# Masking the product of B and C ahead of the gather, and moving two additions to quarters without a split

## What was changed

In quarters 5 to 8 VectorE masks the product of B and C before it gathers a product with the output weights, not after. `slices` moves from quarter 5, ahead of the gather, to quarter 7, behind it. The eight additions of the group before, in quarters 17 to 24 until now, stand in 17 to 22, 24 and 25: quarter 23, which has a split of output weights, has none. The other engines' streams are the same.

```diff
+ADD_QUARTERS = [17, 18, 19, 20, 21, 22, 24, 25]
...
                             if t and kind(t - 1)[2] is not None:
                                 silu(g, t - 1)
-                            if t == 5:
-                                slices(g)
                         if t == 11 and not new:
                             mean_square(g - 1)
+                        if new and 5 <= t < 9:
+                            mask_b_c(g, t - 5)
                         at = out_at(t, new)
                         if at and (late if at[0] else new):
                             gather(g - at[0], at[1], last=not new)
-                        if new and 5 <= t < 9:
-                            mask_b_c(g, t - 5)
+                        if new and t == 7:
+                            slices(g)
                         if new and late and t == 8:
                             mean_square(g - 1)
-                        if new and late and 17 <= t < 25:
-                            add_group(g - 1, t - 17)
+                        if new and late and t in ADD_QUARTERS:
+                            add_group(g - 1, ADD_QUARTERS.index(t))
```

## What the kernel has to compute

```python
proj = einsum('bsd,ed->bse', xn, in_proj_w)          # z, then x | B | C, then dt
hBC  = silu(causal_conv1d(proj_xBC, taps=4))
Y_diag = einsum('bzlhn,bzshn,bhzls,bzshp->bzlhp', C, B, L, x * dt)
Y_off  = einsum('bzlhn,bzhpn,bhzl->bzlhp', C, previous_states, exp(A_cum))
g   = (Y_diag + Y_off + x * D) * silu(z)
out = g * rsqrt(mean of g*g over each group + eps) * norm_w
result = x + out @ out_proj_w.T + ffn(xn)
```

## The kernel as it stood

| | before |
|---|---|
| median of 3 runs | 1656.68 us (1656.33 to 1657.52) |
| profiled execution | 1655.24 us, span 1653.5 us |
| granted TensorE clock, mean | 0.999 |
| TensorE (PE) busy | 1612.9 us, 98% |
| VectorE (DVE) busy | 1263.3 us, 76% |
| ScalarE (ACT) busy | 1174.6 us, 71% |
| GpSimd (POOL) busy | 1068.9 us, 65% |
| DMA traffic | 137.58 MB, mean 83 GB/s |
| chain that ended last, by engine | PE 58%, DVE 16%, ACT 7%, POOL 5%, issue 4% |

### Profiler output for the unedited kernel

The page is one execution under the profiler, slowest core; times in us unless marked ns, Lnnn a source line. Parts: engine busy times, 40 slices in busy tenths (PEclk is TensorE's granted clock), DMA queues, the critical chain, the costliest instruction groups (busy, mean ns, idle before and its releaser), DMA issues.

```text
span 1653.5 us, 24938 instructions
## 1 busy us (share of the span) xinstructions
PE 1612.9 (98%) x8436; PEld 1251.3 (76%) x8436; DVE 1263.3 (76%) x1801; ACT 1174.6 (71%) x2876; POOL 1068.9 (65%) x686
## 2 busy tenths in 40 slices
PE   7999999999999999999999999999999999999997
PEld 5677877777777777777777777777777877777775
DVE  7962777777877688787878687777878687776876
ACT  5411797858787687858787688858786688858783
POOL 1900387747777477747786577747786577747785
PEclk9999999999999999999999999999999999999999
DMA  7000332223222232223231232223232232222221
GB/s 275 1 26 1 96 97 92 88 65 98 82 91 64 77 101 91 79 65 103 78 103 54 79 100 91 79 68 104 82 95 67 73 97 90 77 71 97 84 83 65
DMA packets 65568, 137.58 MB, mean 83 GB/s; under 512 B 5313, under 2 KB 5313, under 8 KB 65441
## 3 DMA queue, kind: packets, MB, share of 16 engines
q1 hardware_dynamic: 65440, 135.98, 25.7%
HBM read 133.34 MB, written 2.62 MB: 82 GB/s over the span
## 4 chain that ended last, share of the span: by engine, by line
PE 58%; DVE 16%; ACT 7%; POOL 5%; issue 4%; DVEq 0%; ACTq 0%; POOLq 0%
PE ps L791 33%; PE ps L805 5%; PE ps L855 5%; PE ps L854 5%; PE ps L853 4%; DVE acc L1113 3%; DVE wo_lo L1084 3%; DVE cv L1017 3%; PE ps L820 2%; ACT dec L939 2%; PE ps L809 2%; ACT cv L924 1%; POOL g_lo L1190 1%; POOL ssq L1196 1%; POOL dec L1181 1%
## 5 line engine op out<-in xcount | busy, mean ns | idle before, releaser
L1181 POOL TENSOR_TENSOR dec<-dec,cb 128x768 f32<-128x768 f32 x256 | 493.9, 1929 | 254.2 <-ACT dec L949 252.4
L1017 DVE SCALAR_TENSOR_TENSOR cv<-ps,par,cv 128x510 f32<-128x510 f32 (+2 forms) x456 | 340.1, 746 | 144.5 <-ACT cv L924 133.7
L791 PE MATMUL ps<-xn_hi,w_hi 128*128 128x512 f32 x1152 | 340.4, 417 | 1.1 <-PEq L243 1.1
L939 ACT ACTIVATE dec<-c_row,c_g 128x128 f32<-128x128 f32 x1024 | 324.8, 390 | 0.0
L791 PE MATMUL ps<-xn_lo,w_hi 128*128 128x512 f32 x1152 | 316.5, 396 | 0.0
L791 PE MATMUL ps<-xn_hi,w_lo 128*128 128x512 f32 x1152 | 315.7, 396 | 0.0
L1190 POOL TENSOR_TENSOR g_lo<-zs,g_hi 128x512 fp32r<-128x512 f32 x128 | 172.0, 1343 | 158.8 <-ACT g_hi L960 158.7
L791 PEld LDWEIGHTS ps<-xn_hi,w_lo 128*128 128x128 f32 x1152 | 217.4, 189 | 53.2
L791 PEld LDWEIGHTS ps<-xn_lo,w_hi 128*128 128x128 f32 x1152 | 216.9, 188 | 52.6
L791 PEld LDWEIGHTS ps<-xn_hi,w_hi 128*128 128x128 f32 x1152 | 196.1, 189 | 49.3 <-issue 20.9
L1171 POOL TENSOR_TENSOR w_lo<-w_raw,w_hi 128x512 fp32r<-128x512 f32 x143 | 205.7, 1439 | 39.9 <-ACT w_hi L897 39.8
(11 more groups left out here) (142 smaller groups left out, 2404.9 us busy)
## 6 DMA issues: line engine op xcount, KB each, us to landing
c_row<-decays SPq DMA_DIRECT2D x128, 512.0 KB, 3.8
w_raw<-w_in SPq DMA_DIRECT2D x146, 260.0 KB, 2.7
wo_raw<-w_out SPq DMA_DIRECT2D x32, 513.0 KB, 3.7
raw_g<-w_gate SPq DMA_DIRECT2D x4, 688.0 KB, 10.5
raw_u<-w_up SPq DMA_DIRECT2D x4, 688.0 KB, 14.8
raw_d<-w_down SPq DMA_DIRECT2D x3, 768.0 KB, 18.0
acc<-x SPq DMA_DIRECT2D x4, 512.0 KB, 5.5
out<-acc SPq DMA_DIRECT2D x8, 256.0 KB, 2.0
```

The costliest lines, as they stand in the source:

```text
L791: mm = pe.matmul(ps[:, t % 3, :], w[:, tile % 2, k, :], v[:, k, n * HT:(n + 1) * HT], start=(w is w_hi and v is xn_hi and k == 0), stop=(w ...
L939: down = act.activation(dec[:, u % 2, 2 * b + e, 2 * z, :], c_row[:, u % 2, e, c:c + P], ACT.Relu, bias=c_g[:, t, h:h + 1], scale=-1.0)
L1017: tap = dve.scalar_tensor_tensor(out=cur, in0=taps_view(ps[:, t % 3, :], 0, S - d), scalar=par[:, tile, 3 - d:4 - d], in1=cur, op0=ALU.mul ...
L1181: pool.tensor_tensor(v, v, cb[:, 2 * n + b, :, :].rearrange("p c l -> p (c l)") .unsqueeze(1).to_broadcast([P, 2, 3 * P]), ALU.mult).then_ ...
```

## Timing with the edit

Change in run time: -0.23%.

| | before | after |
|---|---|---|
| median | 1656.44 us (10 runs, 1655.14 to 1658.58) | 1652.41 us (10 runs, 1651.23 to 1654.76) |
| ratio to before | | 0.9977, 95% interval 0.9968 to 0.9985 |
| profiled execution, span | 1655.24 us, 1653.5 us | 1653.35 us, 1651.6 us |
| TensorE busy | 1612.9 us | 1613.7 us |
| VectorE busy | 1263.3 us | 1273.9 us |

The kernel became 4.0 us faster. The lines of the new kernel are numbered three higher.

What follows compares the result with a forecast made beforehand. TensorE was taken as the bound where the change acts, with at most about 11 us to gain; 5.0 + 4.6 - 3.5 = 6.1 us less gave 1650.5 us, range 1646 to 1655 us.

Steps and rivals of the forecast that it cites:

- the ceiling of 11 us: TensorE's waits for VectorE, 6.1 us ahead of the state product and 5.0 us ahead of B and C's: most to gain.
- The masking would come sooner and its wait vanish: Quarter 5: mask about a microsecond sooner, more than the 0.7 us wait, in each of seven groups; 5.0 us less.
- The addition taken away ahead of the split: Quarter 23: gated z comes 0.66 us sooner, seven times; 4.6 us of the 6.1 us gained.
- The addition in quarter 25 would meet GpSimd's product: Addition ends about 828.8, gating pair about 830.3; TensorE waits about 0.5 us, seven times, giving back 3.5 us.
- VectorE's idle time of nearly 3 us behind quarter 26: Behind quarter 26: this idle time should stop the gating pair's delay from travelling on; no further loss in the sum.
- The way to the other side: Quarter 26's late gating pair delays GpSimd's parts and next products; TensorE waits some 1.5 us more per group; about 1661 us.

## Looking back

### Why the prediction was right in its range, and wrong in two terms

The prediction said 1650.5 us, with 1646 to 1655 as its range, and the measured time is 1652.41 us, ratio 0.9977 (0.9968 to 0.9985). The main cause of the 4.0 us is the first move, the masking ahead of the gather and the slices: with it alone the kernel took 1649.54 us, 7.2 us less than before. The second move, of the additions, costs time: alone it took 1660.07 us, 3.3 us more than before. That the forecast came within 2 us is partly luck: two terms were wrong, by 1.7 us too little gained and by 3.5 us of loss left out, and the two errors partly cancelled. Either error alone would have given about 1648.8 or 1654.0 us, still within the range. The gain is 0.23%, with an interval of 0.15 to 0.32%, so that "over 0.2%" is likely but not certain.

**TensorE as the bound, and the ceiling of 11 us.** The prediction took TensorE as the limit where the change acts, and two waits for VectorE, 6.1 and 5.0 us in all, as what could be gained. The bound was right: every gain and loss in the seven groups shows in the starts of TensorE's state products (its matmuls of the decays with `xdt`). With the full change, but the last addition reading one operand from PSUM, so that neither new wait arose, the kernel became 10.0 us faster, near that ceiling.

**The masking would come sooner and its wait vanish, worth 5.0 us.** This is the first move: the mask of the product of B and C ahead of the gather, and the slices behind it. The mechanism was right and the size too small: seven times 0.96 us, 6.7 us. The wait row says 0.7 us a time, but it counts idle time from the modelled end of the matmul in front. TensorE's timeline before:

```profile
908.80 0.40 PE L855 MATMUL ps<-wo_hi,g_lo 128*128 128x512 f32 x1
909.92 0.70 PE L830 MATMUL ps<-cs,bs 128*128 128x256 f32 x2 [0.72 <-DVE cb L1077]
```

and after:

```profile
906.75 0.40 PE L858 MATMUL ps<-wo_hi,g_lo 128*128 128x512 f32 x1
906.98 0.62 PE L833 MATMUL ps<-cs,bs 128*128 128x256 f32 x2
```

The product of B and C starts 0.23 us behind the matmul in front after the change, and 1.12 us behind it before; so 0.89 us was lost there, not 0.72.

**The addition taken away ahead of the split would give 0.66 us seven times.** Quarter 23, with the split of output weights, lost its addition to the running sum. This was right: in one group the step between the state products of quarters 23 and 25 fell from 11.39 to 10.73 us; over the seven groups the gain was 0.54 to 0.68 us.

**The addition in quarter 25 would meet GpSimd's product and make TensorE wait 0.5 us in quarter 27.** The last addition now stands ahead of the gating pair, VectorE's two instructions that make the gated z which the state product waits for. Right in mechanism and size: the addition took 1.75 us instead of 0.73, and the step from the state product of quarter 25 to that of quarter 27 is 10.98 us instead of 10.47. The cause is shown: an addition of the same shape in the same place with one operand from PSUM took 0.74 us beside a product that ran from 822.63 to 824.6, the new waits vanished, and the kernel took 1645.60 us against 1655.58 before. The Trainium skill's page "SBUF — State Buffer" (section "SBUF: two separate sides") describes such a lock: a VectorE instruction with two inputs in SBUF and a GpSimd instruction that reads SBUF take an exclusive lock on a shared pair of ports, for the whole instruction. The trace agrees: 1.75 us with two SBUF inputs, 0.74 us with one.

**"VectorE's idle time of nearly 3 us behind quarter 26 should stop the delay from travelling on."** This is the step that failed: it put the delay behind quarter 27 at nothing. The idle time stands ahead of VectorE's silu of quarter 26, before:

```profile
832.03 0.69 DVE L1037 SCALAR_TENSOR_TENSOR xs<-th,cv 128x512 f32<-128x512 f32 x1 [2.91 <-POOL ssq L1196]
```

It was a wait for GpSimd's sum of squares, ssq, and ssq follows from the very gating pair that was late, through ScalarE's and GpSimd's parts of gated z. Counted from the state product of quarter 23, the pair began 1.03 us later after the change and silu 0.90 us later, and the gap was 2.79 us long instead of 2.91. So nearly the whole delay passed through the gap: silu, gather, and then the product with the output weights of quarter 28, which waits for that gather. It cost 0.50 us more in each of seven groups, 3.5 us in all. In the run with the last addition's operand in PSUM this wait was gone as well. Idle time absorbs a delay only where what it waits for doesn't descend from the delayed work.

**The way to the other side: a delay by way of GpSimd of 1.5 us a group.** The prediction named it as the way to about 1661 us. The path is the real one; its size was 0.50 us here. With the last addition directly behind the gating pair, where it delays GpSimd's parts and no longer the pair, TensorE lost 1.45 us a group in quarter 28, and the kernel took 1656.63 us, ratio 0.9998 to before.

**What stays uncertain.** Seven groups account for 4.1 us. In the single profiled execution of after, the last group gives part of that back: one silu met a GpSimd product, TensorE then waited 2.67 us, and the lead of its state products over those of before fell from 4.29 to 1.90 us. So that span is only 1.9 us shorter. How often that happens in the ten timed runs can't be read from one trace each, and the agreement of 4.1 with the measured 4.0 us rests on its being rare there. Nor was it tried how much of the 0.96 us is due to the slices and how much to the gather.

### What to carry to other kernels

Before idle time is counted as slack, follow what ends it back to its source: if that is the work being delayed, the gap moves with it. Price an instruction with two SBUF operands on VectorE by what GpSimd does at the moment it would start, 0.7 us or 1.75 us here, and look for an operand that can stay in PSUM. Test each half of a compound change alone: here one half gained 7.2 us and the other lost 3.3.

### What the runs showed of the hardware

**When two engines start a few hundredths of a microsecond apart, which is first decides 1.7 us of silu's time.** In the last group before, silu started at 1611.25 and GpSimd's product at 1611.27; after, it was 1607.64 and 1607.63. Timeline before:

```profile
1611.25 0.69 DVE L1037 SCALAR_TENSOR_TENSOR xs<-th,cv 128x512 f32<-128x512 f32 x1 [3.00 <-POOL ssq L1196]
1611.27 2.36 POOL L1181 TENSOR_TENSOR dec<-dec,cb 128x768 f32<-128x768 f32 x1
```

Timeline after:

```profile
1607.63 1.82 POOL L1184 TENSOR_TENSOR dec<-dec,cb 128x768 f32<-128x768 f32 x1
1607.64 2.36 DVE L1040 SCALAR_TENSOR_TENSOR xs<-th,cv 128x512 f32<-128x512 f32 x1 [3.02 <-POOL ssq L1199]
```

In both traces the engine that came first kept its short time (0.69 us, 1.82 us), and the span of the other holds a wait (2.36 us each).

**A wait of TensorE can cost more than itself.** Behind that late silu TensorE waited 2.67 us. These are the stretches of that wait and after it (us, busy times, granted clock, DMA share, GB/s), for TensorE alone:

```profile
1607.00:1612.00 5.00, 2.38 (x20) 1.00 0.08 29
1612.00:1615.00 3.00, 2.95 (x8) 0.52 0.36 137
```

The granted clock fell to 0.52, close to the lower of its two levels (1.2 of 2.4 GHz), and matmuls of 512 columns took 0.63 us instead of 0.39. The waits of up to 1.2 us within the groups, in the kernel with the addition behind the gating pair, left it at 1.00 (1550 to 1600 us).
